# A gather of updated node rows moved from the edge stage to the node stage before it, and that stage's norm moved between engines

## The edit

`nodes0` now also gathers `x1[dst]` of each edge batch: GpSimd waits until the groups that a batch reaches (`need_x1`, counted in `layer0_sums`) are stored in `x1`, issues the four indirect DMAs, and two batches later stores the rows in edge order to `xd_rows`. `edges1` loads them with one plain DMA a batch. GpSimd's part of the norm goes: its root is a square root on ScalarE with a correction step on VectorE, done for two groups at a time, and VectorE applies the last quarter. The residual `+ x` is a matmul with the identity into the PSUM bank, and the norm reads that bank. `x1` is zeroed in `layer0_sums` as `agg` is. TensorE's lags grow by one to two groups.

```diff
 
-        def zero_part(eng, z):
-
-            if z >= 3:
-                eng.wait_ge(s_zero[z % 3], z // 3 * 16)
-            eng.dma_start(agg.rearrange("n d -> (n d)")[z * P * ZC:(z + 1) * P * ZC]
-                          .rearrange("(p c) -> p c", p=P), zeros[:]).then_inc(s_zero[z % 3], 16)
+        def zero_part(eng, n):
+
+            dram, z = (agg, n) if n < NZ else (x1, n - NZ)
+            if n >= 3:
+                eng.wait_ge(s_zero[n % 3], n // 3 * 16)
+            eng.dma_start(dram.rearrange("n d -> (n d)")[z * P * ZC:(z + 1) * P * ZC]
+                          .rearrange("(p c) -> p c", p=P), zeros[:]).then_inc(s_zero[n % 3], 16)
...
+                    dve.tensor_scalar(reached[:], edge_f[:], dst_f[:, T - 1, P - 1:P], float(B), ALU.subtract,
+                                      ALU.is_le).then_inc(s_begins, 1)
+                    dve.wait_ge(s_begins, 4)
+                    dve.tensor_reduce(reach[:], reached[:], mybir.AxisListType.X, ALU.add).then_inc(s_begins, 1)
...
+            @block.gpsimd
+            def _(pool):
+                last_row = pool.to_reg(N - 1)
+                pool.wait_ge(cleared, 2)
+                for b in range(NB + 2):
+                    if b < NB:
+                        groups = pool.value_load(need_x1[0:1, b:b + 1], min_val=1, max_val=NG)
+                        pool.wait_ge(cleared, 2)
+                        pool.wait_ge(groups_in_x1, groups)
+                        pool.sem_inc(batch_begun, 1)
+                        pool.wait_ge(batch_begun, b + 1)
+                        if b >= U:
+                            pool.wait_ge(xd_out[b % U], b // U * 16)
+                        for t in range(T):
+                            gather_dst(pool, xd[:, b % U, t, :], x1, idx_cols[:, b, 1, t:t + 1].bitcast(U32), last_row)\
+                                .then_inc(xd_in[b % S], 16)
+                    c = b - 2
+                    if c >= 0:
+                        pool.wait_ge(xd_in[c % S], (c // S + 1) * T * 16)
+                        pool.dma_start(xd_rows[c], xd[:, c % U]).then_inc(xd_out[c % U], 16)
+                for u in range(U):
+                    pool.wait_ge(xd_out[u], len(range(u, NB, U)) * 16)
+
...
+                    jb, ub, gb = back(j, u, 9)
+                    if works(gb, NG):
+                        p, t = geometry(gb)
+                        r, s = turn_of(jb, ub)
+                        dve.wait_ge(o_ready, gb + 1)
+                        if late(r):
+                            dve.wait_ge(x1_out[s], r * 16)
+                        dve.tensor_scalar(o[0:p, s, t - 1, :], rows(gb, ub, p, t)[:, t - 1, :],
+                                          rstd[0:p, ub, t - 1:t], shift[0:p, ub, t - 1:t], ALU.mult, ALU.add)\
+                           .then_inc(o_last_ready, 1)
+                    if u % 2 == 0:
+                        ub, gb, k = pair(j, u, 8)
+                        if works(gb, NG):
+                            v = slice(ub, ub + 2)
+                            dve.wait_ge(deviation_ready, k + 1)
+                            dve.reciprocal(guess[:, v], deviation[:, v]).then_inc(guess_ready, 1)
+                            dve.wait_ge(guess_ready, k + 1)
+                            dve.tensor_tensor(square[:, v], guess[:, v], guess[:, v], ALU.mult).then_inc(square_ready, 1)
+                            dve.wait_ge(square_ready, k + 1)
+                            dve.scalar_tensor_tensor(out=error[:, v], in0=square[:, v], scalar=-0.5 / D,
+                                                     in1=spread[:, v], op0=ALU.mult, op1=ALU.mult)\
+                               .then_inc(error_ready, 1)
+                            dve.wait_ge(error_ready, k + 1)
+                            dve.scalar_tensor_tensor(out=rstd[:, v], in0=error[:, v], scalar=1.5, in1=guess[:, v],
+                                                     op0=ALU.add, op1=ALU.mult).then_inc(rstd_ready, 1)
+                            dve.wait_ge(rstd_ready, k + 1)
+                            dve.scalar_tensor_tensor(out=shift[:, v], in0=both[:, v, :, 0], scalar=-0.5,
+                                                     in1=rstd[:, v], op0=ALU.mult, op1=ALU.mult)\
+                               .then_inc(shift_ready, 1)
+                    jb, ub, gb = back(j, u, 6)
+                    if works(gb, NG):
+                        p, t = geometry(gb)
+                        dve.wait_ge(y_ready, gb + 1)
+                        y = rows(gb, ub, p, t)
+                        for c in range(t):
+                            last = dve.bn_stats(stat[0:p, ub, c, :], y[:, c, :])
+                        last.then_inc(stat_ready, 1)
+                    if u % 2 == 1:
+                        ub, gb, k = pair(j, u, 7)
+                        if works(gb, NG):
+                            v = slice(ub, ub + 2)
+                            dve.wait_ge(stat_ready, gb + 2)
+                            dve.tensor_tensor(gap[:, v], stat[:, v, :, 1], stat[:, v, :, 4], ALU.subtract)\
+                               .then_inc(sums_ready, 1)
+                            dve.tensor_tensor(both[:, v], stat[:, v, :, 1:3], stat[:, v, :, 4:6], ALU.add)\
+                               .then_inc(sums_ready, 1)
+                            dve.wait_ge(sums_ready, 2 * k + 2)
+                            dve.scalar_tensor_tensor(out=gap2[:, v], in0=gap[:, v], scalar=D / 4.0, in1=gap[:, v],
+                                                     op0=ALU.mult, op1=ALU.mult).then_inc(gap2_ready, 1)
+                            dve.wait_ge(gap2_ready, k + 1)
+                            dve.scalar_tensor_tensor(out=spread[:, v], in0=both[:, v, :, 1], scalar=D * LN_EPS,
+                                                     in1=gap2[:, v], op0=ALU.add, op1=ALU.add)\
+                               .then_inc(spread_ready, 1)
...
-                        dve.wait_ge(lin2_ready, gb + 1)
-                        if late(r):
-                            dve.wait_ge(o_ready, gb - S + 1)
-                            dve.wait_ge(o_last_ready, gb - S + 1)
-                        dve.tensor_tensor(y[0:pb, s, 0:tb], lin2[0:pb, ub % 2, 0:tb * D].rearrange(
-                            "p (t d) -> p t d", d=D), xs[0:pb, ub, 0:tb], ALU.add).then_inc(y_ready, 1)
...
-                        norm_root(pool, n1, p, t, u, g, half, root_d)
...
+                    jb, ub, g = back(j, u, 8)
+                    if works(g, NG):
+                        p, t = geometry(g)
+                        r, s = turn_of(jb, ub)
+                        act.wait_ge(shift_ready, jb * (U // 2) + ub // 2 + 1)
                         if late(r):
                             act.wait_ge(x1_out[s], r * 16)
-                        norm_apply_act(act, n1, o[:, s], y[:, s], p, t, ub, gb, o_ready)
-                    jb, ub, gb = back(j, u, 1)
-                    if works(gb, NG):
-                        p, t = geometry(gb)
-                        act.wait_ge(lin1_ready, gb + 1)
-                        r, s = turn_of(jb, ub)
-                        if late(r):
-                            act.wait_ge(lin2_ready, gb - S + 1)
-                        act.activation(rT[:, s, 0:t * p], lin1[:, ub % 2, 0:t * p], ACT.Relu,
-                                       bias=bn_shift[:], scale=bn_scale[:]).then_inc(rT_ready, 1)
-                    jb, ub, gb = back(j, u, 6)
-                    if works(gb, NG):
-                        p, t = geometry(gb)
-                        act.wait_ge(o_ready, gb + 1)
-                        act.wait_ge(o_last_ready, gb + 1)
-                        act.dma_start(group(x1, gb), o[0:p, ub % S, 0:t]).then_inc(x1_out[ub % S], 16)
-
-                walk(act, NG, 7, body)
-                for s in range(S):
-                    act.wait_ge(x1_out[s], len(range(s, NG, S)) * 16)
+                            act.sem_inc(groups_in_x1, 1)
+                        y = rows(g, ub, p, t)
+                        for c in range(t - 1):
+                            last = act.activation(o[0:p, s, c, :], y[:, c, :], ACT.Identity,
+                                                  bias=shift[0:p, ub, c:c + 1], scale=rstd[0:p, ub, c:c + 1])
+                        last.then_inc(o_ready, 1)
+                    if u % 2 == 1:
+                        jb, ub, g = back(j, u, 7)
+                        if works(g, NG):
+                            v = slice(ub, ub + 2)
+                            act.wait_ge(spread_ready, jb * (U // 2) + ub // 2 + 1)
+                            act.activation(deviation[:, v], spread[:, v], ACT.Sqrt, scale=1.0 / D)\
+                               .then_inc(deviation_ready, 1)
+                    jb, ub, g = back(j, u, 9)
+                    if works(g, NG):
+                        p, t = geometry(g)
+                        act.wait_ge(o_ready, g + 1)
+                        act.wait_ge(o_last_ready, g + 1)
```

(138 more changed lines are left out.)

33 lines of the change are left out of this document (1 added, 32 removed).

## The computation

```python
# N = 100000 nodes, D = 128, E = 50000 edges sorted by dst, H = 8 heads, fp32
agg = segment_sum(x[src], dst)
h = (1 + eps) * x + agg
h = relu(batchnorm(h @ W1.T + b1))
x = layernorm(x + h @ W2.T + b2)                  # x1 in the kernel
q, k, v = x @ Wq + bq, x @ Wk + bk, x @ Wv + bv
e = edge_attr @ We
logits = sum(q[dst] * (k[src] + e)) / 4           # by head
alpha = segment_softmax(logits, dst)
conv = segment_sum(alpha * (v[src] + e), dst) + x @ Wskip + bskip
h = ln(conv + x, g1, b1)
x = layernorm(x + ln(gelu(h @ Wf1 + bf1) @ Wf2 + bf2 + h, g2, b2))
```

## Baseline

| | before |
|---|---|
| time, median of 3 runs | 4835.35 us (4832.68 to 4837.05) |
| profiled execution | 4828.07 us, span 4826.3 us |
| busy: PE / DVE / ACT / POOL | 83% / 54% / 46% / 76% |
| HBM read, written | 530.15 MB, 285.15 MB |

### Profiler output for the unedited kernel

The page is one execution under the profiler, slowest core; times in us unless marked ns, Lnnn a source line. Parts: engine busy times, 40 slices in busy tenths (PEclk is TensorE's granted clock), DMA queues, the critical chain, the costliest instruction groups (busy, mean ns, idle before and its releaser), DMA issues. The chain is left out here.

```text
span 4826.3 us, 80110 instructions
## 1 busy us (share of the span) xinstructions
PE 4029.2 (83%) x20337; PEld 2838.7 (59%) x20337; DVE 2603.0 (54%) x7776; ACT 2217.7 (46%) x4505; POOL 3687.9 (76%) x4373
## 2 busy tenths in 40 slices
PE   3455366668999799888898988857999999999997
PEld 2444355555666488877888887843444444444443
DVE  2211132227999633333323333337888888888887
ACT  0111000006888633222222222215888888888887
POOL 5777777776999877777777777746777777777777
PEclk7655576669999899999989999978999999999999
DMA  5963398877888644343343443313443434334342
GB/s 198 348 213 100 110 324 282 290 249 244 287 286 287 208 132 125 124 126 117 125 126 115 126 126 116 125 58 126 136 136 133 139 133 137 135 135 139 131 139 84
DMA packets 481208, 804.83 MB, mean 167 GB/s; under 512 B 130264, under 2 KB 143156, under 8 KB 481112
## 3 DMA queue, kind: packets, MB, share of 16 engines
q1 hardware_dynamic: 371358, 607.81, 37.5%
q0 software_dynamic: 63168, 117.46, 8.3%
q10 hardware_dynamic: 46586, 78.43, 4.7%
HBM read 530.15 MB, written 285.15 MB: 169 GB/s over the span
## 5 line engine op out<-in xcount | busy, mean ns | idle before, releaser
L842 POOL TENSOR_TENSOR n_norms_root<-n_norms_spread,half 128x12 f32<-128x12 f32 x205 | 467.6, 2281 | 351.4 <-DVE n_norms_spread L832 351.2
L1647 PE MATMUL n_lin_p<-n_hT,Wf_s 128*128 128x512 f32 x1568 | 704.9, 592 | 1.9 <-ACT n_hT L1669 1.9
L1627 PE MATMUL n_lin_p<-n_act_T,Wf_s 128*128 128x512 f32 x1568 | 703.4, 591 | 3.5 <-DVE n_wT L1703 3.5
L1683 ACT ACTIVATE n_act_T<-n_lin_p,bf_col 128x512 f32<-128x512 f32 (+1 forms) x784 | 537.1, 686 | 289.7 <-PE n_lin_p L1647 287.8
L329 POOL DMA_INDIRECT l_rows<-in_x,idx_cols x392 | 397.2, 1013 | 155.0 <-issue 152.9
L329 POOL DMA_INDIRECT e_xs<-x,e_idx x392 | 403.2, 1029 | 125.2 <-issue 117.6
L324 POOL DMA_INDIRECT agg<-l_sums_back,idx_cols x392 | 404.4, 1032 | 119.5 <-issue 113.7
L706 PE MATMUL l_G<-l_h 128*128 128x129 f32 x1564 | 322.1, 378 | 199.2 <-DVE l_h L638 198.8
L1426 POOL DMA_INDIRECT e_xd<-x,e_idx x392 | 393.8, 1004 | 119.6 <-issue 119.6
L324 POOL DMA_INDIRECT agg<-e_att,e_idx x392 | 390.0, 995 | 124.1 <-issue 119.1
L1647 PEld LDWEIGHTS n_lin_p<-n_hT,Wf_s 128*128 128x128 f32 x1568 | 283.4, 191 | 283.3 <-issue 280.8
(11 more groups left out here) (233 smaller groups left out, 9877.1 us busy)
## 6 DMA issues: line engine op xcount, KB each, us to landing
n_agg<-agg SPq DMA_DIRECT2D x390, 256.0 KB, 3.5
agg<-zeros SPq DMA_DIRECT2D x50, 1000.0 KB
l_x<-in_x SPq DMA_DIRECT2D x195, 256.0 KB, 4.2
l_agg<-agg SPq DMA_DIRECT2D x195, 256.0 KB, 4.0
n_x<-in_x SPq DMA_DIRECT2D x195, 256.0 KB, 3.1
x<-n_o ACTq DMA_DIRECT2D x195, 256.0 KB
e_x_rows<-x SPq DMA_DIRECT2D x195, 256.0 KB
skipped<-e_skip SPq DMA_DIRECT2D x195, 256.0 KB, 3.4
```

The lines of the kernel that those rows point to most:

```text
L842: pool.tensor_tensor(n.root[:, u], n.spread[:, u], by_kind(half), ALU.pow).then_inc(n.root_ready, 1)
L1627: mm = pe.matmul(lin2_p[:, 0:t * p], Wf2_s[:, f, :], act_T[:, ub % 2, f, 0:t * p], start=(f == 0), stop=(f == F - 1))
L1647: pe.matmul(lin1_p[:, f, 0:t * p], Wf1_s[:, f * D:(f + 1) * D], hT[:, ub % S, 0:t * p], start=True, stop=True).then_inc(lin1_ready, 1)
L1683: act.activation(act_T[:, ub % 2, f, 0:t * p], lin1_p[:, f, 0:t * p], ACT.Gelu, bias=bf1_col[:, f:f + 1]).then_inc(gelu_ready, 1)
```

## A guess before measuring

GpSimd's indirect DMAs were taken to bound the edge stage, TensorE next, with TensorE also full in layer 0's node stage: 4835 - 255 + 170 + 15 + 5 = 4770 us, called 4780 for norm-chain waits; range 4690 to 4890.

## Timing with the edit

New time over old: 1.0033, so close to no change.

The changed kernel takes 4851.09 us (median of 9 runs, 4843.84 to 4856.93) against 4833.27 us of the kernel before (9 runs): a ratio of 1.0033, 95% interval 1.0022 to 1.0043. It is slower by a third of a per cent, where 4780 us was forecast.

What follows compares the result with a forecast made beforehand.

Steps and rivals of the forecast that it cites:

- a chance of 0.19: Whole kernel: that the change makes it slower, chance 0.19, against 0.75 for faster and 0.06 for within 0.2%.
- GpSimd's twelve indirect DMAs a batch set the pace of the edge stage: Layer-1 edge stage: twelve DMAs at 1.31 us make 15.7 us a batch; without the four gathers GpSimd needs 10.5 us.
- TensorE would be next: Layer-1 edge stage: TensorE, waiting 1.64 us a batch for the gather, is the next limit, at most 14.15 us a batch.
- TensorE would need about 13.2 us a batch: Layer-1 edge stage: between 14.15 us and 12.7 us if the clock rises from 0.91 to full; 13.2 taken.
- 98 batches times 2.6 us saved: Layer-1 edge stage: every batch saves 2.6 us, 255 us in all.
- the strongest way to a slower kernel, at 4930 us: Both stages: clock does not rise (160 us saved) and node groups stretch to 3.9 us (235 us added): about 4930 us.
- the node stage of layer 0 was as full on TensorE as on GpSimd: Layer-0 node stage: GpSimd busy 117 of 121 us; TensorE's four steps take 2.70 us a round with almost no gap.
- one more matmul of 512 columns would lengthen each group: Layer-0 node stage: the fp32 identity matmul takes a group from 2.7 to about 3.6 us, 170 us added over 196.
- The gathers in that stage: Layer-0 node stage: 392 gathers, 5.3 us a batch of two groups plus a store, fit beside 7 us.
- the longer norm chain: Layer-0 node stage: waits between ScalarE and VectorE in the norm, for which 4770 us was raised to 4780.
- the last batches' gather would hang over the stage's end by 15 us: End of the layer-0 node stage: last batches can be gathered only after the last rows are stored, 15 us more.
- zeroing a second array would cost 5 us: First stage: zeroing x1 costs some 5 us, as the DMA queues have room late in it.

## Afterwards

### Why the prediction was wrong

The time was forecast at 4780 us, faster than 4833; it came out at 4851 us, slower by 0.33%. That lies inside the range of 4690 to 4890 us, but on the side that had been given a chance of 0.19.

The main cause has two parts. The residual as a matmul with the identity made the node stage of layer 0 152 us longer (535.6 to 687.7 us, first to last transpose; 121 us of it went when the matmul was cut to 8 of 512 columns), and the edge stage gave back only 160 us of the 231 it could have (1504.7 to 1344.9 us), since TensorE fetched its loop's instructions again at each of the loop's nine turns. With TensorE's edge loop moved by 126 instructions and nothing else changed in it, the kernel took 4789.58 us, 0.8% faster than before, and the edge stage 1273.7 us. Moved by 256 instructions instead it took 4863.27 us, and the stalls were back.

- That GpSimd's twelve indirect DMAs a batch set the pace of the edge stage and TensorE would be next: right. GpSimd idled afterwards (193 us of 600 ahead of its gathers), and TensorE's waits for the gather (62.5 us of 600) went.
- That TensorE would need about 13.2 us a batch, as its clock would rise once the waits were gone: right within a loop's body (13.08 us a batch). The step that failed is the multiplication, 98 batches times 2.6 us saved: 255 us forecast, 160 measured. It took all batches as alike, but at the first turn of the eight-batch loop the batch before it took 17.03 us and the one behind it 16.23. The extra 7.1 us are 3.8 us of waiting for instructions, with packets of 16.4 KB on an instruction queue, and a clock that then ran at its lower level for some microseconds: eight matmuls took 2.08 us instead of 1.16. Nine such turns cost 70 us; with the loop moved the stage was 71 us shorter. The clock's mean in the loop was 0.96, and 1.00 with the loop moved. The other 24 us were not there to save: 98 batches at the 15.8 us read from the middle of the stage would be 1548 us, but the old stage took 1504.7, as its first nine batches already took 13.08 us each; that a batch takes 13.08 and not 13.2 makes up for part of this.
- That the strongest way to a slower kernel, at 4930 us, was a clock that does not rise (160 us saved in the edge stage) together with a node stage of 3.9 us a group: the 160 us came out by coincidence. The clock did rise, from 0.91 to 0.96, and what was lost beside it were the waits at the turns; the node stage stayed at 3.5 us.
- That the node stage of layer 0 was as full on TensorE as on GpSimd, so that one more matmul of 512 columns would lengthen each group: right, 0.78 us a group (687.7 less 535.6 over 195), forecast 0.87. With that matmul cut to 8 columns the stage took 567.1 us and the kernel 4734.30 us. The gathers in that stage and the longer norm chain, for which 10 us had been put on the sum, are hidden behind it: TensorE was busy for 600.00 of 600 us.
- That the last batches' gather would hang over the stage's end by 15 us: right in kind, 31 us in size. Three batches of 5.86 us and the store were left when the last rows went out, some 20 us, and one DRAIN instruction on GpSimd at the stage's end took 9.22 us instead of 0.49, which the sum did not have; why it did stays open.
- That zeroing a second array would cost 5 us: it cost nothing, the node stage began at 1108.6 us against 1108.8, and between 1110.5 and 1113.1 in the other runs, one of the old kernel among them. The room was not late in that stage, where the DMA engines were 0.8 busy before the change, but in its middle, where they were 0.3 busy.

The kernel before ran nearly the same loop, six instructions shorter, without one instruction packet from 2100 to 2700 us. Its page would not have shown the danger: the code of a different stage, grown by the change, pushed the loop to a bad place. Even there the old kernel would not have felt it: with its own loop moved by 126 instructions, packets and stalls of up to 2.8 us appeared at five of the nine turns and the time was 4829.30 us, against 4829.32 for the old kernel run beside it, where TensorE waits for the gather anyway.

### What to carry to other kernels

When a change takes the pace from one engine and gives it to another, the costs that the second one could hide come due, so price a whole turn of its loop and not one body. In the trace of a long unrolled loop look at the instruction queues and at waits on "issue" ahead of the body's first operation; if both are there, shift or shorten the code before judging the change. And a helper engine's work is not relieved by moving it to an engine that is as full in that stage: here 0.96 us of matmul replaced a vector add that stood beside TensorE's work. No run puts that add back on VectorE, so what this would give is not shown.

### What the runs showed of the hardware

The same loop of 1680 TensorE instructions (202 matmuls and weight loads in each of 8 batches by the trace, the rest waits, register operations and the branch) ran without fetches at its turns in one place and with about 9 packets of 16.4 KB a turn in another, 126 instructions away; a move by 256 kept the bad place. A fetched turn held TensorE for 2.9 to 3.8 us and left it at the lower clock for some microseconds more: in the turn shown the granted clock was 0.50 from 2150 to 2156 us. In the kernel before, a move of its loop by 126 instructions brought fetches at five of nine turns only.

The Trainium skill, Runtime: NRT & Kernel Launch, section Instruction fetch mechanics, says that instructions are refilled in blocks of 16 KiB (256 instructions), that TensorE's instruction memory has room for 2048 of them, and that a taken branch whose target lies outside the current window of two such blocks waits for a fetch. The packets of 16.4 KB, the stall at the loop's branch and the unchanged stalls after a move by 256 agree. The window of two blocks does not: 1674 instructions are 6.5 blocks, and that loop turned in the kernel before without a packet, so by the measurement more than two blocks are held. As an estimate from the section's figures, 1680 instructions touch seven or eight blocks depending on where they begin. That the eighth is one too many would explain the runs in which every turn or none was fetched, but not the four turns without a fetch in the old kernel's moved loop; no run here shows which blocks are held.

The other instruction queue, queue 14, carried 30 packets of 8 KB in 600 us of the changed kernel's edge stage, with or without TensorE's fetches (31 with the loop moved), and none in the same stretch of the kernel before, also not with its loop moved; whose they are the traces do not say, and no wait of TensorE went with them.
